# Reordering SyncE's transfers in the attention stage of a transformer block (VectorE decays the diagonal)

## The diff under test

The body of SyncE's `step` gets a new order. Before, a step issues: low (two units ahead), up, the second shift, values, the first inverse, the sums of the second half of the unit before, the stores of outputs, the sums of the first half, the rows of the maxima and the first shift of the next unit, the second inverse. After, it issues: the first inverse, the second shift, the sums of the second half, up, values, stores, the sums of the first half, rows of the maxima and first shift, the second inverse, and last low, now three units ahead. One more low load stands ahead of the loop. No transfer is added or dropped, and no other engine's program changes. The helpers that the steps call are among the functions shown above.

```diff
--- before.py
+++ after.py
@@ -650,38 +650,38 @@
                 sp.dma_start(t["attn_t"][b, u * UH + h, :, hf * HALF:(hf + 1) * HALF],
                              out_t[h * VW:h * VW + HD, n % OUTS, :]).then_inc(out_stored[n % OUTS], 16)
 
-        def step(b, u, last):
-            unit = UNITS * b + u
+        def step(unit):
+            nonlast = unit < UNITS * B - 1
             if unit > 0:
 
                 sp.wait_ge(exp_done, SCORE_TILES * unit)
                 sp.wait_ge(diag_decayed, 2 * DIAG * unit)
-            if not (last and u >= UNITS - 2):
-                load_low(b if u < 2 else b + 1, (u + 2) % UNITS)
-            if not (last and u == UNITS - 1):
-                load_up(b if u < UNITS - 1 else b + 1, (u + 1) % UNITS)
+                spread_inverse(unit - 1, 0)
+                load_shift(unit, 1)
+                turn_sums(unit - 1, 1)
+            if nonlast:
+                load_up((unit + 1) // UNITS, (unit + 1) % UNITS)
+                if unit > 0:
+                    sp.wait_ge(pv_done, STEPS * unit)
+                load_v((unit + 1) // UNITS, (unit + 1) % UNITS)
+            if unit > 1:
+                store_out(unit - 2, 1)
             if unit > 0:
-                load_shift(unit, 1)
-                sp.wait_ge(pv_done, STEPS * unit)
-            if not (last and u == UNITS - 1):
-                load_v(b if u < UNITS - 1 else b + 1, (u + 1) % UNITS)
-            if unit > 0:
-                spread_inverse(unit - 1, 0)
-                turn_sums(unit - 1, 1)
-                if unit > 1:
-                    store_out(unit - 2, 1)
                 store_out(unit - 1, 0)
             turn_sums(unit, 0)
-            if not (last and u == UNITS - 1):
-                load_max_rows(unit + 1, (u + 1) % UNITS)
+            if nonlast:
+                load_max_rows(unit + 1, (unit + 1) % UNITS)
                 load_shift(unit + 1, 0)
             if unit > 0:
                 spread_inverse(unit - 1, 1)
+            if unit + 3 < UNITS * B:
+                load_low((unit + 3) // UNITS, (unit + 3) % UNITS)
 
 
         load_up(0, 0)
         load_v(0, 0)
         load_low(0, 1)
+        load_low(0, 2)
         load_max_rows(0, 0)
         load_shift(0, 0)
         load_shift(0, 1)
@@ -696,13 +696,8 @@
                          (w["wgu"][LAST_I:P, full, :], t["w_up"][0:P - LAST_I, :]),
                          (w["wgu"][:, full + 1:GC, :], t["w_up"][P - LAST_I:FF, :].rearrange("(k p) n -> p k n", p=P))):
             sp.dma_start(dst, src).then_inc(weights_loaded, 16)
-        for u in range(UNITS):
-            step(0, u, False)
-        for b in range(1, B - 1):
-            for u in range(UNITS):
-                step(b, u, False)
-        for u in range(UNITS):
-            step(B - 1, u, True)
+        for unit in range(UNITS * B):
+            step(unit)
         turn_sums(UNITS * B - 1, 1)
         spread_inverse(UNITS * B - 1, 0)
         spread_inverse(UNITS * B - 1, 1)
```

## The computation

```python
h = _layernorm(x, axis=-1) * (1 + ca) + sa
# _L0_attn_ref(h, ...), per batch and head:
scores = jnp.einsum('bhqd,bhkd->bhqk', qh, k_rec) / math.sqrt(d)
decay = jnp.exp(-LAMBDA_DECAY * jnp.abs(t[:, None] - t[None, :]))
scores = scores * decay[None, None, :, :]
attn = jax.nn.softmax(scores, axis=-1)
out = jnp.einsum('bhqk,bhkd->bhqd', attn, v_rec)
...
x = x + ga * out @ W_o
h = _layernorm(x, axis=-1) * (1 + cb) + sb
x = x + gb * _L0_ffn_ref(h, w_gate, w_up, w_down)
```

## Where the time went without the edit

| | before |
|---|---|
| median of 3 runs | 2914.84 us (2914.68 to 2922.9) |
| profiled execution: its time, its span | 2926.85 us, 2925.1 us |
| mean granted clock of TensorE | 0.894 |
| PE (TensorE matmul) busy | 2553.3 us, 87% |
| DVE (VectorE) busy | 2323.5 us, 79% |
| ACT (ScalarE) busy | 1544.4 us, 53% |
| POOL (GpSimd) busy | 997.4 us, 34% |
| DMA moved | 323.90 MB, mean 111 GB/s |

### One profiled run, no edit

One profiled execution on the slowest core, in us unless ns is written; L12 is line 12 of the kernel. 1 busy time (PEld: TensorE's weight loads), 2 busy tenths in 40 slices (PEclk: granted clock), 3 DMA queues, 4 the chain that ended last, 5 costly groups with the idle time before them and its releaser, 6 DMA issues. The chain is left out here.

```text
span 2925.1 us, 40449 instructions
## 1 busy us (share of the span) xinstructions
PE 2553.3 (87%) x12710; PEld 1036.7 (35%) x12710; DVE 2323.5 (79%) x4627; ACT 1544.4 (53%) x2984; POOL 997.4 (34%) x865
## 2 busy tenths in 40 slices
PE   5888689988889888889979898888886799999998
PEld 3333213322222222223222222222222466666665
DVE  5889788976777777678767787777773799999997
ACT  3666427765666566657656675666573122222221
POOL 3666611212221222122112212221231356556554
PEclk9677659998999899989998998999897799999999
DMA  4777964675676577657765774676540111111110
GB/s 145 258 248 243 251 136 88 139 128 100 117 123 121 101 122 119 118 101 132 117 116 110 121 128 103 123 117 123 99 110 21 45 42 44 40 42 44 40 35 19
DMA packets 282949, 323.90 MB, mean 111 GB/s; under 512 B 55664, under 2 KB 183408, under 8 KB 282608
## 3 DMA queue, kind: packets, MB, share of 16 engines
q1 hardware_dynamic: 273520, 312.93, 51.2%
q10 hardware_dynamic: 9216, 8.39, 0.9%
HBM read 234.17 MB, written 85.46 MB: 109 GB/s over the span
## 5 line engine op out<-in xcount | busy, mean ns | idle before, releaser
L885 ACT ACTIVATE probs<-score_ps 128x512 f32<-128x512 f32 (+1 forms) x2048 | 1064.5, 571 | 645.4 <-PE score_ps L802 539.0
L928 DVE CUSTOM_DVE_ANT_0 unread<-max_ps,toeplitz_sb 128x1024 bf16<-128x1024 f32 x1024 | 1216.7, 1219 | 175.1 <-PE max_ps L773 165.5
L773 PE MATMUL max_ps<-k_low,q_low 96*128 96x512 bf16 x2048 | 753.7, 410 | 224.4 <-DVE row_max L928 204.0
L830 PE MATMUL pv_ps<-probs,v 128*32 128x512 f32 x4096 | 569.3, 629 | 0.0
L731 POOL TENSOR_TENSOR diag<-diag,shift 128x512 f32<-128x512 f32 x256 | 333.3, 1302 | 640.4 <-DVE diag L963 634.9
L802 PE MATMUL score_ps<-q_low,k_low 99*128 99x512 bf16 (+3 forms) x1280 | 427.4, 336 | 5.6 <-ACT probs L885 4.7
L797 PE MATMUL score_ps<-q_up,k_up 99*128 99x512 bf16 (+3 forms) x1280 | 412.6, 323 | 6.0 <-ACT probs L885 4.7
L737 POOL TENSOR_TENSOR out_t<-out_t,inverse_rows 128x512 f32<-128x512 f32 x64 | 82.9, 1295 | 811.3 <-DMA inverse_rows<-inverse_dram 808.9
L773 PEld LDWEIGHTS max_ps<-k_low,q_low 96*128 96x128 bf16 x2048 | 201.6, 101 | 406.5 <-DVE row_max L928 306.6
L1338 PE MATMUL gu_ps<-wgu_t,turned 128*128 128x512 f32 (+1 forms) x768 | 315.6, 561 | 0.8 <-DVE hid L1490 0.8
L797 PEld LDWEIGHTS score_ps<-q_up,k_up 99*128 99x128 bf16 x1280 | 125.0, 98 | 441.4 <-ACT probs L885 373.5
(11 more groups left out here) (151 smaller groups left out, 2778.1 us busy)
## 6 DMA issues: line engine op xcount, KB each, us to landing
shift<-max_whole_dram SPq DMA_DIRECT2D x64, 1024.0 KB, 7.3
splits<-parts SPq DMA_DIRECT2D x128, 384.0 KB, 2.6
q_low<-splits SPq DMA_DIRECT2D x192, 128.0 KB, 6.2
k_low<-splits SPq DMA_DIRECT2D x192, 128.0 KB, 9.5
q_up<-splits SPq DMA_DIRECT2D x192, 128.0 KB, 11.2
k_up<-splits SPq DMA_DIRECT2D x192, 128.0 KB, 14.7
v_padded<-v_out SPq DMA_DIRECT2D x64, 256.0 KB, 3.7
v<-v_padded SPq DMA_DIRECT2D x32, 512.0 KB, 21.2
```

The costliest lines, as they stand in the source:

```text
L773: mm = pe.matmul(max_ps[:, i % 2, half * HALF:(half + 1) * HALF], low[0][u][0:KROWS, h, qb * P:(qb + 1) * P], low[1][u][0:KROWS, h, half * ...
L830: mm = pe.matmul(pv_ps[h * VW:(h + 1) * VW, :], v[u % 2][:, kb, h, :], probs[:, g % PROBS, h, :], start=(kb == 0), stop=(kb == TILES - 1))
L885: nc.scalar.activation(probs[:, g % PROBS, h, first:end], score_ps[:, i % 2, first:end], ACT.Exp).then_inc(exp_done, 1)
L928: nc.vector.tensor_tensor_reduce(unread[:, i % 2, :], max_ps[:, i % 2, :], toeplitz[:, at:at + S], 1.0, -3.0e38, ALU.mult, ALU.max, row_ma ...
```

## On the chip

New time over old: 0.9715, so faster.

| | before | after |
|---|---|---|
| median | 2914.76 us | 2829.63 us (2826.44 to 2833.8, 4 runs) |
| ratio to before, 95% interval | | 0.9715 [0.9672, 0.9758] |
| span of the profiled execution | 2925.1 us | 2830.7 us |
| PE / DVE / ACT busy | 2553.3 / 2323.5 / 1544.4 us | 2534.7 / 2332.7 / 1541.7 us |
| mean granted clock | 0.894 | 0.910 |

The kernel is 85 us faster where 190 us was forecast, and lies outside the range. The work of the engines is nearly the same, and the bytes are the same. What changed lies in the attention stage: the first and the last of its exponentials on the ordinary blocks started at 414.0 and 2218.4 us before and start at 413.8 and 2121.3 us now.

A forecast was written before the change was run, and what follows sets the result against it. Bound by the step pace of TensorE, ScalarE and VectorE and a late chain of small transfers; 8.2 us less 1.8 us per unit, 6.4 us times 30, saves 190 us, giving 2725 us, range 2685 to 2785 us.

The forecast's parts named there:

- Where the stall came from: VectorE's step 10 waits for sums reloaded after the other half's inverse write, behind 3.5 MB of loads; 28 waits, 8.1 us each.
- The length of an undisturbed unit: Attention unit without the wait: halves of 23.3 us and an estimated 24.6 us, 47.9 us in all, against 56.1 us now.
- the prediction's upper bound for the gain: At most 8.2 us per unit can go, in about 30 units: 245 us.
- SyncE's chain after the change: SyncE's serial chain per unit: about 56 us, less 19 us no longer waited, plus 10 us of new waits, near 48 us.
- new waits: In SyncE's new order, some 10 us per unit: first-half sums behind up and value loads, first inverse behind low loads.
- 1.8 us for all late arrivals: Taken off the 8.2 us per unit for what still comes late, leaving 6.4 us times 30 units, 190 us.
- The way to the other side: Low and up loads delay small writes, SyncE's chain reaches 57 us per unit: 0.9 us more each, 2942 us; slower 0.02.

## Afterwards

### Why the prediction was right about the cause and wrong about the size

The main cause of the measured outcome: the change ended VectorE's wait for the sums (226.2 us in 1600 us before, 4.2 us in 1500 us after) by putting the small writes ahead of the bulk loads, but SyncE's serial chain, its issues and its waits for its own small writes one after the other, set the length of a unit before and still sets it. A unit went only from 57.7 to 54.6 us, and 3.1 us times about 30 units is 93 us; the spans differ by 94.4 us and the medians by 85 us. With the writes of the sums taken out of SyncE's queue the kernel took 2721.3 us, and with seven eighths of the low bytes left out 2649.4 us, so the rest of the forecast gain was there to be had and was held back by that chain. How the chain reaches the engines is seen at the start of a unit: TensorE waits there for the rows of the maxima, which SyncE issues behind the sums of the first half.

**Where the stall came from: right.** The prediction said that VectorE's inversion at step 10 waits for sums that SyncE reloads late, since the first inverse's write stands behind 3.5 MB of loads. The second shift, another 1 MB, stands among them, so it is 4.5 MB. With the small chain moved ahead of the bulk and low left at two units ahead the kernel took 2824.6 us, with low alone moved to the end and three units ahead 2900.1 us. So the order of the small writes is what gains; the place of low alone gives some 20 us (ratio 0.9932).

**The length of an undisturbed unit: right.** It was put at 47.9 us, from the distance of two copies of the output and two more exponentials. With seven eighths of the low bytes left out a unit took 47.6 us and the kernel 2649.4 us, 265 us below before, where the prediction's upper bound for the gain was 245 us.

**SyncE's chain after the change: wrong, and this is the step that failed.** The prediction took 56 us, less 19 us no longer waited, plus some 10 us of new waits, near 48 us (these terms add up to 47 us). The term that was mis-sized is that of the new waits, for which no source was given: they were 18.0 us instead of 10. Also, the 56 us was 57.7 us. In the new order the first inverse still waits 10.8 us, behind low; the sums of the second half wait 7.1 instead of 3.9 us, behind the shift; those of the first half 5.2 instead of 1.2 us, behind up and values. So 18.1 us went and 10.8 + 3.2 + 4.0 = 18.0 us came, and the waits in sum stayed as they were, 29.2 and 29.0 us. What the unit lost, it lost in SyncE's issues, 27.8 us before and 25.0 us after, in which up to 1.5 us of waiting for TensorE are hidden before the change. The forecast unit was 47.9 us and 1.8 us for all late arrivals, 49.7 us; the measured one is 54.6 us, and 4.9 us times 30 is 147 us. Against that, a unit before was 57.7 and not 56.1 us, which is 48 us back. The difference, 99 us, is nearly all of the 105 us by which the forecast missed 2829.6 us.

**The way to the other side: right in kind.** Low loads holding up the first inverse and up loads holding up the sums were named as what could spoil the gain. They did, but the chain came to 54.6 and not to the 57 us at which the kernel would have been slower.

Why the waits moved instead of vanishing: a small write is complete only when much of the bulk in flight ahead of it has drained, and SyncE waits for it before it issues anything more. One and the same 1 MB shift, moved from in front of one write to behind it, took 3.1 us off that wait, added 1.3 us to the next, and left the kernel at 2788.0 us; so the waits do not move in full each time. The bytes are unchanged by a new order, and a unit has about 6.3 MB to move (3 MB of low and up, 0.5 of values, 2 of shifts, 0.5 of spread inverses, 0.25 of outputs) whichever write stands behind them. A hardware queue of its own does not help a write either: issued by ScalarE while up and values were in flight, the sums could be reloaded only 11.4 us later (6.6 us from SyncE's queue, where it was issued later in the burst). What that run gained came from issuing early, so that the landing went by while SyncE waited for something else. The Trainium skill, "DMA: Bandwidth & Descriptors", section "Issuing engines are not separate DMA queues", says that transfers started by different engines run on the same 16 DMA engines, and that several issuers save only issue time. By that rule the landing should not shorten, and the trace agrees. The same page, section "Queues, rings and completion order", says that the increment of a transfer's semaphore lands only after every earlier write of that DMA engine, across its queues. The 11.4 us agree with it, though no run here separates this from plain sharing of the engines, so which of the two holds up the write stays open.

Where the stall sits now: at the first step of a unit. In 600 to 2100 us TensorE waited 101.0 us before its first score tiles (26 times) and GpSimd 278.7 us for the shift (27 times). Behind one such wait of 3.56 us the granted clock was 0.57 for 4 us, near the 1.2 GHz level, and it was 0.50 to 0.69 behind 23 of the 26, and 1.00 behind three, of 1.09, 1.60 and 2.77 us. So most of these stops cost more than their length.

What stays open: by how much the chain would have to shrink with all bytes kept before the engines bind. With the sums written by ScalarE these waits were 25.0 us and a unit was 49.7 us, 2.1 us above the 47.6 us of the run with most of the low bytes left out. With the small writes moved ahead and low left at two units ahead the waits were 19.5 us, but TensorE waited for low, 4.2 us a unit, and the unit took 54.1 us; an order that has both the short waits and low in time was not run.

### What to carry to other kernels

A queue that waits for its own small writes is a serial chain: write down, for one period, its issues and every wait with the bytes ahead of each small write, both in the old and in the new order. Moving bulk loads from in front of one such write puts them in front of the next, where a part of the wait or all of it comes back, and in these runs only writes issued early enough to land during another wait, or fewer bytes, or a bulk load moved to where it adds less wait than it takes away, shortened the chain. The upper bound of a reordering is the engines' own period, but the forecast is the longer of that and the new chain; and a load moved for a chain's sake has a deadline of its own, as low had at step 8: with low only two units ahead and 19.5 instead of 29.0 us of waits in the chain, the kernel took 2824.6 us, no faster than the 2829.6 us of the whole change.

### What was not expected of the hardware

The record of the same transfer's issue was longer where more transfers stood ahead of it. SyncE's issue of the values' load took 2.55 us a unit before, right behind the 24 loads of low and up and a shift, and 0.56 us after, behind the 12 of up; the two writes of the inverse 1.73 and 0.91 us. These two make 2.8 us, all of what the issues of a unit got shorter by, and most of the 3.1 us that the change gained per unit. But a part of it is a wait for TensorE: the load also waits for the last product of the unit before, and the list of SyncE's waits in 600 to 2000 us has for this, before and then after:

```profile
SPq L608 <- PE pv_ps L830: 36.7, 20, 4.4
```

```profile
SPq L608 <- PE pv_ps L825: 1.1, 3, 0.4
```

That is up to 1.5 of the 2.0 us by which this load's issue got shorter. In the unit of the following lines no such wait is listed, and the issues of the load and of the inverse are still 1.22 and 1.27 us long, against 0.42 us for the load in a unit after the change. That the number of transfers ahead is the reason for this rest is read from the two orders and was not tried by itself. In the timeline of before and then of after:

```profile
1333.65 1.22 SPq L608 DMA_DIRECT2D v<-v_padded  x1
1334.91 1.27 SPq L638 DMA_DIRECT2D inverse_dram<-inverse  x1
```

```profile
1296.96 0.42 SPq L608 DMA_DIRECT2D v<-v_padded  x1
```

And a write of 8 KB, issued by ScalarE in a hardware queue that held nothing else, could be reloaded only 11.4 us after its issue while 2 MB of loads were in flight, where one with no bulk load close ahead of it, before the change, was followed by its reload after 1.7 us (1307.54 to 1309.26 us).
